# Masks of the wide diagonal score pieces: from a TensorE matmul into the VectorE maximum

## What was changed

Diagonal pieces of 384 and 512 columns get no mask matmul. VectorE computes their maximum with one operation that adds a bf16 tile to the PSUM bank and takes the maximum of the sum; the tile is zero in its first 384 columns and the triangle in its last 128. The sum is written back to the bank. Of these pieces there are 16 in a unit (tiles 2, 3, 6 and 7, four heads each), 128 in all. The narrower diagonal pieces keep the matmul. In the loop over the units the wait ahead of the new operation stands on an instruction of its own, a nop, as `loop_wait` gives it.

```diff
-        tri_b = sb("tri_b", [P, P], BF16)
+        tri_wide = sb("tri_wide", [P, CH], BF16)
+        tri_b = tri_wide[:, CH - P:CH]
...
-                    diagonal = piece == a // TPC
+                    diagonal = piece == a // TPC and red_heads(a, piece) > 1
...
+            nc.vector.memset(tri_wide[:, 0:CH - P], 0.0).then_inc(const_cut, 1)
...
             def ring_item(item, bank, after_count, unit, par, prev_unit, prev_par):
                 kind, a, h, piece = item
-                dve.wait_ge(ring_full, after_count)
+                cut = kind == "red" and piece == a // TPC and red_heads(a, piece) == 1
+                if cut:
+                    loop_wait(dve, ring_full, after_count)
+                else:
+                    dve.wait_ge(ring_full, after_count)
...
-                    nc.vector.reduce_max(mp[:, at:at + heads], src[:, 0:heads * n].rearrange("p (h n) -> p h n", n=n), AX.X
-                                         ).then_inc(ring_free, 1)
+                    if cut:
...
+                        nc.vector.tensor_tensor_reduce(src[:, 0:n], src[:, 0:n], tri_wide[:, CH - n:CH], 1.0, LOWEST,
+                                                       ALU.add, ALU.max, mp[:, at:at + 1]).then_inc(ring_free, 1)
+                    else:
+                        nc.vector.reduce_max(mp[:, at:at + heads], src[:, 0:heads * n].rearrange("p (h n) -> p h n", n=n),
+                                             AX.X).then_inc(ring_free, 1)
```

More of the change, by code:

```diff
@@ L63 @@
 NEG_BIG = -1e30
+LOWEST = -3e38
 STEPS = [(c, j, max(0, j * P - c * CH)) for c in range(2) for j in range(KT) if j * P < (c + 1) * CH]
@@ L623, in ring_item @@
                         for k in range(red_heads(a, piece)):
-                            last = nc.tensor.matmul(out[:, (k + 1) * n - P:(k + 1) * n], ident_b[:], tri_b[:], start=False,
+                            last = nc.tensor.matmul(out[:, (k + 1) * n - P:(k + 1) * n], ident_b[:], tri_b, start=False,
                                                     stop=True, skip_group_check=True)
@@ L675, in _ @@
             pe.wait_ge(stack_ones, 1)
-            pe.wait_ge(const_cut, 3)
+            pe.wait_ge(const_cut, 4)
             pe.wait_ge(stack_in[0][0], 16 * HALF_LOADS)
@@ L1057, in _ @@
             nc.vector.tensor_copy(ident_b[:], ident[:]).then_inc(const_cut, 1)
-            nc.vector.tensor_copy(tri_b[:], tri_f[:]).then_inc(const_cut, 1)
+            nc.vector.tensor_copy(tri_b, tri_f[:]).then_inc(const_cut, 1)
+            nc.vector.memset(tri_wide[:, 0:CH - P], 0.0).then_inc(const_cut, 1)
             nc.vector.tensor_copy(sides[:], sides_f[:]).then_inc(const_cut, 1)
@@ L1124, in _ @@
             last_part(4 * NC - 1)
+            dve.wait_ge(const_cut, 4)
             def ring_item(item, bank, after_count, unit, par, prev_unit, prev_par):
                 kind, a, h, piece = item
-                dve.wait_ge(ring_full, after_count)
+                cut = kind == "red" and piece == a // TPC and red_heads(a, piece) == 1
[3 more added lines that the diff above has]
+                    dve.wait_ge(ring_full, after_count)
                 src = ps_ring[bank]
```

## What the kernel has to compute

```python
kqv = x @ Wqkv + bqkv
kqv = kqv.reshape(b, s, 3, NUM_HEADS, HEAD_SIZE)
q = kqv[:, :, 0]
k = kqv[:, :, 1]
v = kqv[:, :, 2]
scores = jnp.einsum('bsnh,btnh->bnst', k, q) / math.sqrt(HEAD_SIZE)
ones = jnp.ones_like(scores)
scores = jnp.triu(scores) + -10000.0 * jnp.tril(ones, k=-1)
attn = jax.nn.softmax(scores, axis=2)
out = jnp.einsum('bnkq,bknh->bqnh', attn, v)
out = out.reshape(b, s, NUM_HEADS * HEAD_SIZE)
return out @ Wo + bo
```

## Baseline

| what | value |
|---|---|
| median of three runs | 649.28 us |
| the profiled execution, its own time | 650.13 us |
| span of its trace | 648.4 us |
| TensorE busy | 598.6 us (92%) |
| VectorE busy | 425.2 us (66%) |
| ScalarE busy | 299.8 us (46%) |
| GpSimd busy | 144.3 us (22%) |
| mask matmuls, L624, whole kernel | 256, mean 224 ns of pipelined time |
| row maxima, L1134, whole kernel | 304, 181.1 us, mean 655 ns |

### Its profile

How to read it: one execution, slowest core, us unless ns; L and a number is a source line. 1 busy time by engine, 2 the same in 40 slices (tenths; PEclk the granted TensorE clock), 3 DMA queues, 4 the chain that set the end, 5 groups by cost and what they waited for, 6 DMA issues and landing times.

```text
span 648.4 us, 11636 instructions
## 1 busy us (share of the span) xinstructions
PE 598.6 (92%) x3862; PEld 408.3 (63%) x3862; DVE 425.2 (66%) x814; ACT 299.8 (46%) x452; POOL 144.3 (22%) x214
## 2 busy tenths in 40 slices
PE   1798999997959888999999999999998999999996
PEld 0587888886858643343434343444345989889885
DVE  6786535457388857788888888888854454645432
ACT  1542333332248635657666666666665232332321
POOL 4223000014071232232424242424241010100000
PEclk9998999997989869999999999999999999999999
DMA  9300000000016850121202021220000000000000
GB/s 305 121 2 1 1 1 0 0 0 0 0 26 177 248 137 2 51 58 43 75 25 74 25 74 42 57 67 9 2 2 1 1 2 32 2 32 0 23 10 33
DMA packets 25936, 28.49 MB, mean 44 GB/s; under 512 B 4144, under 2 KB 22576, under 8 KB 25904
## 3 DMA queue, kind: packets, MB, share of 16 engines
q1 hardware_dynamic: 25904, 28.08, 15.1%
HBM read 19.48 MB, written 8.39 MB: 43 GB/s over the span
## 4 chain that ended last, share of the span: by engine, by line
PE 86%; DVE 6%; issue 3%; ACT 2%; DMA 1%; SPq 1%; POOL 0%; DVEq 0%; ACTq 0%; POOLq 0%
PE bank L480 27%; PE pair L495 13%; PE bank L660 11%; PE pair L645 10%; PE bank L618 10%; PE bank L573 3%; PE pair L439 3%; PE bank L624 2%; DVE xn L953 2%; PE pair L467 1%; PE bank L583 1%; DVE mp L1134 1%; PE bank L633 1%; DMA w_raw<-in_w2t 1%; PE pair L601 1%
## 5 line engine op out<-in xcount | busy, mean ns | idle before, releaser
L1134 DVE TENSOR_REDUCE mp<-bank 128x1 f32<-128x512 f32 (+3 forms) x304 | 181.1, 655 | 42.8 <-PE bank L624 28.6
L480 PE MATMUL bank<-xt,w 128*128 (+1 forms) x768 | 190.8, 398 | 2.5 <-DVE xt L961 2.5
L879 ACT ACTIVATE probs<-pair 128x1024 f32<-128x1024 f32 (+1 forms) x192 | 150.1, 812 | 72.8 <-PE pair L645 71.7
L480 PEld LDWEIGHTS bank<-xt,w 128*128 128x128 f32 x768 | 142.5, 192 | 31.1 <-DVE xt L961 2.9
L495 PE MATMUL pair<-w,uh 128*128 128x256 f32 x512 | 103.8, 286 | 3.1 <-DVE ul L1022 1.7
L618 PE MATMUL bank<-ks,qs 96*128 96x512 bf16 (+3 forms) x384 | 101.7, 336 | 2.6 <-DVE mp L1134 1.6
L1017 DVE TENSOR_TENSOR u<-u,bank 128x512 f32<-128x512 f32 x64 | 43.8, 684 | 85.7 <-PE bank L480 84.9
L645 PE MATMUL pair<-qs,ks 99*128 99x512 bf16 (+3 forms) x384 | 93.9, 329 | 0.7 <-ACT probs L879 0.4
L788 ACT CAST uh<-u 128x512 fp32r<-128x512 f32 x64 | 39.6, 620 | 111.1 <-DVE u L1017 108.9
L495 PEld LDWEIGHTS pair<-w,uh 128*128 128x128 f32 x512 | 85.0, 193 | 6.6 <-DVE w L1027 2.2
L660 PE MATMUL bank<-probs,vg 128*32 128x512 f32 (+3 forms) x768 | 82.3, 500 | 0.9 <-ACT probs L879 0.7
(11 more groups left out here) (107 smaller groups left out, 509.2 us busy)
## 6 DMA issues: line engine op xcount, KB each, us to landing
parts<-stage SPq DMA_DIRECT2D x32, 192.0 KB, 2.9
qs<-parts SPq DMA_DIRECT2D x16, 192.0 KB, 2.9
qs<-parts SPq DMA_DIRECT2D x48, 64.0 KB, 2.6
ks<-parts SPq DMA_DIRECT2D x16, 192.0 KB, 3.0
ks<-parts SPq DMA_DIRECT2D x48, 64.0 KB, 2.6
x<-in_x SPq DMA_DIRECT2D x4, 512.0 KB, 9.5
out_tokens<-x SPq DMA_DIRECT2D x4, 512.0 KB, 3.0
w_raw<-in_w2t SPq DMA_DIRECT2D x1, 1024.0 KB, 6.3
```

Source lines behind the costliest of these rows:

```text
L480: last = nc.tensor.matmul(ps[hc % 2][:], w[:, wp, d, hc * P:(hc + 1) * P], xt[:, bass.ds(c, 1), xp, d, :].rearrange("p o t -> p (o t)"), s ...
L879: nc.scalar.activation(probs[:, s % RING, 2 * p:2 * p + 2, 0:CH - q0], ps_s[p][:, :, 0:CH - q0], ACT.Exp, scale=SCALE).then_inc(p_done, 1)
L1134: nc.vector.reduce_max(mp[:, at:at + heads], src[:, 0:heads * n].rearrange("p (h n) -> p h n", n=n), AX.X).then_inc(ring_free, 1)
```

## On the chip

The edit cost 2.1% of the run time.

The changed kernel takes 663.9 us, the median of four runs (662.84 to 664.61), against 649.71 us for the kernel before in the same comparison: a ratio of 1.0211, 95% interval 1.0193 to 1.0229. The change makes the kernel 14.2 us slower. The spans of the two traces differ by 13.5 us (661.9 and 648.4).

What follows compares the result with a forecast made beforehand. TensorE was taken to bound the kernel where the change acts, in the attention stage. The sum was 649.3 - 7 + 4 = 646.3 us, range 642 to 655, with chances of 0.50 faster, 0.16 within 0.3% and 0.34 slower.

Steps and rivals of the forecast that it cites:

- the term for what the change adds: On VectorE in the attention stage: accumulator reads and nops at the new maxima, put at 4 us more in the sum.
- The gain: On TensorE's path in attention: 128 mask matmuls removed, about 0.055 us each, at most about 7 us less.
- The new operation: On VectorE: add and maximum run at about the plain maximum's rate, plus 0.08 to 0.15 us for each piece.
- a good half of the gain of 0.9 us: In each unit: of 0.9 us of matmuls gained, a good half given back as TensorE waits for a bank.
- the first unit's maxima: With no attention steps between the pieces, the extra VectorE time may show in full there, 1 to 2 us.
- The way to the other side: New operation over 0.2 us dearer: VectorE paces masked pieces, a unit loses 1.5 us or more net, near 657 us.

## Afterwards

### Why the prediction was wrong

**The main cause.** The change makes the kernel 14.2 us slower because of how VectorE's loop over the units lies in its program: it grew from 210 to 274 instructions (32 accumulator reads and 32 no-ops more) and starts at instruction 318 instead of 300, and now code is loaded at each of the two jumps back, 4 transfers of 8 KB each time where the kernel before has none. VectorE stops twice at each, for 2.73 and 1.66 us at the first, TensorE runs out of banks, and its clock falls to 1.2 GHz behind that, from 392 to 400 us after the second. Together the two jumps cost 11.4 us: five of the eight units (a unit is one batch entry with four heads), counted from first maximum to first maximum, took 164.4 us, where five undisturbed ones take 5 x 30.60 = 153.0. Two runs show it from both sides: with nothing but 24 no-ops ahead of the loop the changed kernel took 653.3 us instead of 663.9; and the kernel before, with its matmul masks and plain maxima and no-ops alone added until its loop lay as in the changed kernel, took 663.7 us instead of 649.8. The first of the two shows that 274 instructions can run without the stops when they start elsewhere. Whether 210 that start at 318 would have them was not run.

The Trainium skill, "Runtime: NRT & Kernel Launch", section "Instruction fetch mechanics", says that a taken branch whose target is no longer in the engine's two-page window of code has to wait for a fetch. These traces agree that a fetch follows such a jump, with 4 transfers at each; that the same 274 instructions started 24 later cause none shows that it hangs on where the loop starts too. The page's figure of 16 KiB a block isn't what this queue moved: 24 transfers of 0.20 MB are 8.3 KB each. That the window lost the start of the loop by one block too many is argued from the placement, not seen in the trace.

**Step by step.** The step that failed is the term for what the change adds, 4 us in the sum. It was worked out from the time that the accumulator read and the no-op take on VectorE, 0.08 to 0.15 us for each piece, and from nothing else; what these instructions do as code in a loop was put at nothing, without a reason. In its place the runs showed 11.4 us at the two jumps back. The terms as they were measured: 3.5 us less for the masks, where 7 were forecast; 4.8 us more for the new operation in an undisturbed loop (seven times 0.68, below), where 4 were forecast; 11.4 us more at the jumps. They make 12.7 of the 14.2 us; the other 1.5 us are not placed, and single runs of the kernel before lie up to 4.0 us apart (647.67 to 651.67).

The gain: TensorE bounds the stage, and so the 128 mask matmuls were taken to be worth up to 7 us. Left out with nothing put in their place, they gave 3.5 us. VectorE, at 84% busy on average, then ran twelve maxima back to back, and that stretch became 0.23 us shorter (7.09 us against 7.32), not 0.44; further on in the unit TensorE waited once for VectorE (0.11 us) and once for the probabilities from ScalarE and GpSimd (0.15 us).

The new operation: it was estimated at 0.08 to 0.15 us more than the maximum. It paces VectorE by about 0.05 us more: 0.65 us from start to start for 512 columns and 0.52 for 384, where the plain maximum needs 0.60 ((1.89 - 0.68) / 2 for three in a row) and 0.47 ((1.95 - 0.55) / 3 for four). Its 141 ns accumulator read is mostly hidden behind the next piece. Here are two of them in a row in the changed kernel's timeline:

```profile
350.26 0.73 DVE L1144 CUSTOM_DVE_ANT_0 bank<-bank,tri_wide 128x512 f32<-128x512 f32 x1
350.91 0.14 DVE L1144 DVE_READ_ACCUMULATOR2_ANT mp<- 128x1 f32 x1
350.91 0.73 DVE L1144 CUSTOM_DVE_ANT_0 bank<-bank,tri_wide 128x512 f32<-128x512 f32 x1
351.56 0.14 DVE L1144 DVE_READ_ACCUMULATOR2_ANT mp<- 128x1 f32 x1
```

Even so it gave back more than the masks brought. Sixteen times 0.05 us is 0.8 us a unit of 30.36 us (the prediction took a unit as about 28 us, on which its sum does not rest); the units went from 29.92 us with the masks merely left out to 30.60 with the new operation in an undisturbed loop, 0.68 us longer, and 0.24 longer than before the change. The prediction had the right mechanism for this part (TensorE waiting for a bank) and said that a good half of the gain of 0.9 us would be lost; measured, more than all of it was. With 24 no-ops ahead of the loop and so no stops, TensorE's waits for the new operation from 300 to 450 us, and three pieces of the chain of waits, are:

```profile
PE bank L620 <- DVE mp L1144: 1.4, 5, 0.3
323.86 0.15 DVE mp L1147
...
326.81 0.59 DVE bank L1144
...
328.10 0.15 DVE mp L1144
```

The first line says 1.4 us in five waits, where the kernel before has no wait for VectorE in the same list. From 323.86 to 328.25 us the chain is on VectorE, its queue and issue times, where that of the kernel before is on TensorE.

For the first unit's maxima, ahead of the loop, 1 to 2 us more were forecast. The first maximum of the next set came 0.3 us later than before (258.08 against 257.79 us), so next to nothing of it showed.

The way to the other side was named with 657 us, as VectorE setting the pace if the operation cost over 0.2 us more. It cost 0.05, so the 14.2 us did not come about that way. Without the stops the change would still not have paid: 653.3 us with the loop moved, of which some 2 us are the added no-ops, and 649.5 us with the loop written out, no different from 649.8 for the kernel before, whose loop was left as it is.

### What to carry to other kernels

Before adding instructions to an engine's loop, count the loop's instructions and note where it starts, not only their durations: an accumulator read and a no-op for each of 32 operations cost more as code than as time. An idle time put down to an operand that had long been ready, right behind a jump back, together with instruction transfers in the same microseconds, pointed to code loading here; moving the loop by some no-ops, with nothing in it changed, told it from the cost of the operations themselves. And when an engine that is 84% busy sits behind a ring of three buffers, removing work from the engine that is 99% busy gains only until another engine sets the pace for a stretch; here half of the gain was left.

### What the runs showed of the hardware

At a jump back whose code had to be loaded, VectorE stood still 2.73 us ahead of the first operation (2.65 at the second jump) and 1.66 us more after two of them (1.44). About 1 us of the first figure is there without any loading. What that cost the kernel was 4.5 us at the first jump and 6.9 at the second (two units of 65.73 and 68.08 us, less 61.20), and the second has the longer stretch at the 1.2 GHz level. In the kernel with the old operations and no-ops it was 5.8 and 4.9 us (67.23 and 66.28 less 61.40). A loop of 210 instructions that started at 300, and one of 274 that started at 342, had no such loads; one of 274 that started at 318 had 4 at each jump with either set of operations. The add and maximum over a PSUM bank, written back to the same bank, took 721 ns for 512 columns against 683 for the plain maximum.
